# Attention scores contracted over 64 rows, with the heads split over the two halves of the partitions

## The diff under test

The contraction goes from 80 rows to 64 (16 for ALiBi and the maximum, three blocks of 16; the product of the two low halves goes). Heads with `h // 4` even sit in partitions 0 to 63, the others in 64 to 127, and `KX` is there twice. `max_scores` now makes two tiles at once, those of heads `h` and `h + 4`, and takes both banks at its start; `score` issues the products of both halves one behind the other. A mask over 128 rows becomes two over 64 rows each. Maxima come as a pair after each half of a unit's scores instead of one tile after each quarter. The rows of the maxima come back with two transfers instead of one; some expert weights and a small scratch area lie elsewhere.

```diff
+        ID2 = grid(o, 2, P, BF16)
+        MASK2 = grid(o, 2, P, BF16)
-        QX = grid(32 * K, HEADS, T, F16)
-        QROWS = 80
+        QX = grid(32 * K, HEADS // 2, T, F16)
+        def row_half(h):
+            return slice(64 * (h // 4 % 2), 64 * (h // 4 % 2) + 64)
+        def slot_of(h):
+            return 4 * (h // 8) + h % 4
...
-        max_groups = [(tt, h) for tt in range(TT) for h in range(0, HEADS, max_heads(tt))]
-        places = [((TT, i), 2) for i in range(1, 5)] + [((TT + 1, i), 4 if i == 4 else 3) for i in range(5)]
+        max_groups = [(tt, h + a) for tt in range(TT) for h8 in range(0, HEADS, 8) for h in range(h8, h8 + 4, max_heads(tt))
+                      for a in (0, 4)]
+        places = [((TT, i), 2) for i in range(1, 5)] + [((TT + 1, i), 4 if i > 2 else 2) for i in range(5)]
         places += [(("p", i), 6) for i in range(len(proj[1]))]
-        places += [(("u", u, i), 1) for u in range(NU) for i in range(4)]
+        places += [(("u", u, i), 2) for u in range(NU) for i in (1, 3)]
...
-                sp.dma_start(QX[6:7, :, tile], m_dram[:, tile].rearrange("(a h) t -> a h t", a=1)).then_inc(S("m_in"), 16)
+                rows = m_dram[:, tile].rearrange("(g a n) t -> a g n t", a=2, n=4)
+                for a in range(2):
+                    sp.dma_start(QX[64 * a + 6:64 * a + 7, :, tile].rearrange("p (g n) t -> p g n t", n=4),
+                                 rows[a:a + 1]).then_inc(S("m_in"), 16)
...
             def max_scores(tt, h):
-                ring_max.wait_free(pe, key)
+                pair = [(tt, h), (tt, h + 4)]
+                for key in pair:
+                    ring_max.wait_free(pe, key)
+                tile, keys = slice(P * tt, P * tt + P), slice(512 * b, 512 * b + w)
                 for i in range(g):
-                    dst = ring_max.at(key)[:, w * i:w * i + w]
-                    mm(dst, QX[0:QROWS, h + i, P * tt:P * tt + P], KX[0:QROWS, 512 * b:512 * b + w], start=True, stop=True)
-                    ins = mm(dst[:, w - P:w], IDB, MASKQ, start=False, stop=True, skip_group_check=True)
-                ins.then_inc(ring_max.full(key), 1)
+                    dst = [ring_max.at(key)[:, w * i:w * i + w] for key in pair]
+                    for d, (_, first) in zip(dst, pair):
+                        mm(d, QX[row_half(first), slot_of(first) + i, tile], KX[row_half(first), keys], start=True, stop=True)
+                    for c in range(2):
+                        for d, key in zip(dst, pair):
+                            r = row_half(key[1])
+                            ins = mm(d[:, w - P:w], MASK2[r, c, :], ID2[r, c, :], start=False, stop=True, skip_group_check=True)
+                            if i == g - 1 and c == 1:
+                                ins.then_inc(ring_max.full(key), 1)
...
-            def score(u, half, i):
+            def score(u, half):
+                ring_sc.wait_free(pe, key)
+                dst = ring_sc.at(key)
+                first = 16 * G + 8 * half
+                for i in range(2):
+                    h = first + 4 * i
+                    ins = mm(dst[:, i, :], KX[row_half(h), keys], QX[row_half(h), slot_of(h):slot_of(h) + 4, tile],
+                             start=True, stop=j < tt % 4)
+                if j == tt % 4:
+                    for c in range(2):
+                        for i in range(2):
+                            r = row_half(first + 4 * i)
+                            mask = MASK2[r, c, :].rearrange("p (a t) -> p a t", a=1).to_broadcast([64, 4, P])
+                            ins = mm(dst[:, i, :], ID2[r, c, :], mask, start=False, stop=c == 1)
+                ins.then_inc(ring_sc.full(key), 1)
...
-                    for i in range(4):
-                        score(u, i // 2, i % 2)
-                        maxima(("u", u, i))
-                        max_transposes(("u", u, i))
+                    for half in range(2):
+                        score(u, half)
+                        maxima(("u", u, 2 * half + 1))
+                        max_transposes(("u", u, 2 * half + 1))
```

More of the change, by code:

```diff
@@ L234, in sandwich @@
         o += 2 * P
[L235 to L240, removed]
+        ID2 = grid(o, 2, P, BF16)
+        o += 4 * P
+        MASK2 = grid(o, 2, P, BF16)
+        o += 4 * P
         SMALL = at(o, (ARENA - o) // 4)
@@ L262, in sandwich @@
         LT = small(NE, NE)
-        CMP = small(2, NE * NE)
-        QX = grid(32 * K, HEADS, T, F16)
-        QROWS = 80
+        CMP = grid(129 * K, 2, NE * NE)
+        QX = grid(32 * K, HEADS // 2, T, F16)
[3 more added lines that the diff above has]
+            return 4 * (h // 8) + h % 4
         QK_OUT = [[at((96 + 4 * i + 2 * half) * K, 512, F16) for half in range(2)] for i in range(2)]
@@ L274, in sandwich @@
         RDEN = grid(128 * K, 2, 16)
-        EWQ = at(32 * K, HEADS * T, F16).rearrange("p (s b t) -> p s b t", s=HEADS, b=HF)
+        EWQ = at(32 * K, HEADS // 2 * T, F16).rearrange("p (s b t) -> p s b t", s=HEADS // 2, b=HF)
         EW = [[grid((o + 4 * h) * K, KC, D, F16) for h in range(2)] for o in (120, 96)]
-        for b, count in ((0, 4), (1, 2)):
-            EW += [[EWQ[:, KC * (2 * i + h):KC * (2 * i + h + 1), b, :] for h in range(2)] for i in range(count)]
+        EW += [[EWQ[:, KC * (2 * i + h):KC * (2 * i + h + 1), 0, :] for h in range(2)] for i in range(2)]
+        EW += [[grid((o + 4 * h) * K, KC, D, F16) for h in range(2)] for o in (64, 72)]
+        EW += [[EWQ[:, KC * (2 * i + h):KC * (2 * i + h + 1), 1, :] for h in range(2)] for i in range(2)]
         YACC = grid(132 * K, 2, D)
@@ L513, in minus_max_rows @@
                 if tt:
-                    sp.wait_ge(S("m_in"), 16 * tt)
-                sp.dma_start(QX[6:7, :, tile], m_dram[:, tile].rearrange("(a h) t -> a h t", a=1)).then_inc(S("m_in"), 16)
+                    sp.wait_ge(S("m_in"), 32 * tt)
+                rows = m_dram[:, tile].rearrange("(g a n) t -> a g n t", a=2, n=4)
+                for a in range(2):
+                    sp.dma_start(QX[64 * a + 6:64 * a + 7, :, tile].rearrange("p (g n) t -> p g n t", n=4),
+                                 rows[a:a + 1]).then_inc(S("m_in"), 16)
             load_codes(0)
@@ L567, in qk_load @@
                 if key[0] == "k":
-                    for row, half in ((16, 0), (32, 0), (48, 1), (64, 1)):
-                        sp.dma_start(KX[row:row + HD, tokens], k_dram[half][:, tokens]).then_inc(S(f"qx{b}"), 16)
+                    for row, half in ((16, 0), (32, 0), (48, 1)):
+                        for a in (0, 64):
+                            sp.dma_start(KX[a + row:a + row + HD, tokens], k_dram[half][:, tokens]).then_inc(S(f"qx{b}"), 16)
                     return
                 j = key[1]
-                for row, half in ((16, 1), (32, 0), (48, 0), (64, 1)):
-                    src = q_dram[half][P * j:P * j + P, tokens].rearrange("(h d) t -> d h t", d=HD)
-                    sp.dma_start(QX[row:row + HD, 8 * j:8 * j + 8, tokens], src).then_inc(S(f"qx{b}"), 16)
+                for row, half in ((16, 1), (32, 0), (48, 0)):
+                    for a in range(2):
+                        src = q_dram[half][P * j + 64 * a:P * j + 64 * a + 64, tokens].rearrange("(h d) t -> d h t", d=HD)
+                        r = 64 * a + row
+                        sp.dma_start(QX[r:r + HD, 4 * j:4 * j + 4, tokens], src).then_inc(S(f"qx{b}"), 16)
             with nc.allow_non_contiguous_dma(reason="rows of 1 KiB"):
@@ L579, in _ @@
                     ring_d.wait_full(sp, 4 * b + 3)
-                    sp.dma_start(QX[0:16, :, tokens], I["alibi_q"]).then_inc(S(f"qx{b}"), 16)
-                    if b == 0:
-                        sp.dma_start(KX[0:16], I["alibi_k"]).then_inc(S("qx0"), 16)
+                    for a in range(2):
+                        sp.dma_start(QX[64 * a:64 * a + 16, :, tokens], I["alibi_q"][a]).then_inc(S(f"qx{b}"), 16)
+                        if b == 0:
+                            sp.dma_start(KX[64 * a:64 * a + 16], I["alibi_k"]).then_inc(S("qx0"), 16)
                     mine = proj[b][:-1]
@@ L611, in _ @@
             nc.gpsimd.memset(L32[:, 0:LA_N], 0.0).then_inc(S("lora_zero_a"), 1)
[L613 to L622, removed]
+            nc.gpsimd.memset(ID2, 0.0).then_inc(S("cst"), 1)
+            nc.gpsimd.memset(MASK2, 0.0).then_inc(S("cst"), 1)
+            pool.wait_ge(S("cst"), 2)
+            for a in range(2):
+                for c in range(2):
+                    ident, mask = ID2[64 * a:64 * a + 64, c, :], MASK2[64 * a:64 * a + 64, c, :]
+                    nc.gpsimd.affine_select(out=ident, in_=ident, compare_op=ALU.not_equal, fill=1.0, base=64 * c,
+                                            pattern=[[-1, P]], channel_multiplier=1).then_inc(S("masks"), 1)
+                    nc.gpsimd.affine_select(out=mask, in_=mask, compare_op=ALU.is_ge, fill=NEG, base=-64 * c,
```

(37 more changed lines are left out.)

## The computation

```python
qkv = hidden_states @ Wqkv
q = qkv[..., :nH * d].reshape(B, S, nH, d)        # nH = 32, d = 16
k = qkv[..., nH * d:nH * d + d]
v = qkv[..., nH * d + d:]
scores = jnp.einsum('bqhd,bkd->bhqk', q, k) * scale
alibi = slopes[:, None, None] * (pos_k - pos_q)
scores = jnp.where(causal, scores + alibi, NEG_INF)
probs = jax.nn.softmax(scores, axis=-1)
attn = jnp.einsum('bhqk,bkd->bqhd', probs, v).reshape(B, S, H)
return attn @ Wo
```

## The kernel as it stood

| | |
|---|---|
| median of 3 runs | 898.88 us (898.25 to 899.89) |
| the profiled execution | 899.59 us, span 897.8 us |
| TensorE (PE) busy | 754.3 us, 84% |
| VectorE (DVE) busy | 583.3 us, 65% |
| ScalarE (ACT) busy | 472.4 us, 53% |
| L1443, products for the maxima | 256, 71.8 us |
| L1444, their masks | 256, 53.6 us |
| L1547, scores | 160, 57.7 us |
| L1562, weighting | 320, 42.6 us |
| L1129, row maxima on VectorE | 176, 108.1 us |
| L843, exponentials on ScalarE | 80, 80.5 us |

### One profiled run, no edit

How to read it: one execution, slowest core, us unless ns; L and a number is a source line. 1 busy time by engine, 2 the same in 40 slices (tenths; PEclk the granted TensorE clock), 3 DMA queues, 4 the chain that set the end, 5 groups by cost and what they waited for, 6 DMA issues and landing times.

```text
span 897.8 us, 10669 instructions
## 1 busy us (share of the span) xinstructions
PE 754.3 (84%) x4094; PEld 350.4 (39%) x4094; DVE 583.3 (65%) x1010; ACT 472.4 (53%) x640; POOL 4.7 (1%) x11
## 2 busy tenths in 40 slices
PE   0132898999999869999858799999977999999996
PEld 0110333444444334544444334433323444444443
DVE  7689966898885337573577776667766545544433
ACT  5989978999993324442330154554643333333322
POOL 2000000000000000000000000000000000000000
PEclk9999998999999989999976999999988999999999
DMA  9942422234230401141502550000250000000000
GB/s 248 167 100 83 125 71 70 71 122 124 72 93 1 177 14 47 48 72 47 100 1 26 112 128 3 2 1 1 95 188 1 1 12 12 12 1 13 13 12 23
DMA packets 25778, 56.35 MB, mean 63 GB/s; under 512 B 4944, under 2 KB 13104, under 8 KB 23552
## 3 DMA queue, kind: packets, MB, share of 16 engines
q1 hardware_dynamic: 25728, 55.68, 23.9%
HBM read 51.34 MB, written 4.33 MB: 62 GB/s over the span
## 4 chain that ended last, share of the span: by engine, by line
PE 67%; DVE 17%; ACT 7%; issue 4%; DMA 3%; SPq 1%; DVEq 0%; ACTq 0%
PE psum L1303 43%; PE psum L1443 3%; DVE arena L1129 3%; PE psum L1562 3%; PE psum L1480 3%; PE psum L1407 3%; DVE arena L922 3%; ACT arena L667 2%; PE psum L1547 2%; DVE arena L902 2%; DMA arena<-in_codes_attn 2%; PE psum L1294 2%; ACT arena L653 2%; PE psum L1464 1%; PE psum L1444 1%
## 5 line engine op out<-in xcount | busy, mean ns | idle before, releaser
L1303 PE MATMUL psum<-arena 128*128 128x512 f16 (+3 forms) x2096 | 417.3, 359 | 27.4 <-DVE arena L922 14.2
L1303 PEld LDWEIGHTS psum<-arena 128*128 128x128 f16 x2096 | 190.9, 99 | 250.8 <-issue 22.6
L667 ACT ACTIVATE arena<-arena 128x1024 f32<-128x1024 f32 x174 | 170.2, 1048 | 8.6 <-DVE arena L941 8.5
L1129 DVE TENSOR_REDUCE arena<-psum 128x1 f32<-128x512 f32 (+3 forms) x176 | 108.1, 638 | 45.8 <-PE psum L1444 44.0
L843 ACT ACTIVATE arena<-psum 128x1024 f32<-128x1024 f32 x80 | 80.5, 1023 | 65.2 <-PE psum L1549 32.8
L653 ACT ACTIVATE arena<-psum 128x512 f16<-128x512 f32 (+1 forms) x74 | 39.7, 559 | 103.6 <-PE psum L1407 50.4
L1278 DVE TENSOR_TENSOR arena<-arena 128x512 f32<-128x512 f32 x56 | 38.8, 692 | 82.5 <-ACT arena L883 81.8
L922 DVE SCALAR_TENSOR_TENSOR arena<-psum,arena 128x512 f16<-128x512 f32 (+1 forms) x74 | 46.2, 643 | 61.0 <-ACT arena L653 60.8
L883 ACT ACTIVATE arena<-psum,arena 128x512 f32<-128x512 f32 x64 | 42.9, 682 | 73.6 <-PE psum L1303 70.6
L1443 PE MATMUL psum<-arena 80*128 80x128 f16 (+3 forms) x256 | 71.8, 320 | 10.8 <-DVE arena L1129 8.2
L653 ACT ACTIVATE arena<-arena 128x512 f16<-128x512 f32 (+5 forms) x68 | 62.3, 953 | 31.0 <-DVE arena L1057 17.6
(11 more groups left out here) (97 smaller groups left out, 673.1 us busy)
## 6 DMA issues: line engine op xcount, KB each, us to landing
arena<-in_w_e SPq DMA_DIRECT2D x8, 1024.0 KB, 4.9
arena<-in_codes_gu SPq DMA_DIRECT2D x14, 512.0 KB, 7.2
arena<-in_codes_attn SPq DMA_DIRECT2D x8, 512.0 KB, 13.2
arena<-in_x SPq DMA_DIRECT2D x4, 1024.0 KB, 8.0
arena<-q_half SPq DMA_DIRECT2D x32, 128.0 KB, 4.3
arena<-in_scales_gu SPq DMA_DIRECT2D x14, 256.0 KB
arena<-in_codes_down SPq DMA_DIRECT2D x7, 512.0 KB, 6.1
arena<-in_scales_down SPq DMA_DIRECT2D x14, 256.0 KB
```

Of the source, the lines that this page charges most:

```text
L667: nc.scalar.activation(WB[n % 8], WB[n % 8], ACT.Prelu, bias=bias, scale=scale, alpha=slope).then_inc(S("line"), 1)
L1129: V.tensor_reduce(MX[:, tt, h:h + g], ring_max.at(key)[:, 0:g * w].rearrange("p (g w) -> p g w", g=g), AX_X, ALU.max).then_inc(ring_max.fr ...
L1303: ins = mm(dst, l, r, start=(i == 0), stop=(i == len(pairs) - 1))
```

## Expected

The prediction took TensorE's issue to bound the maxima stage before, and the two-bank chain of pairs after. It summed 898.9 + 6 (units with maxima) - 2 (units without) = 903 us, range 886 to 918.

## On the chip

New time over old: 1.0284, so slower.

The changed kernel takes 924.86 us (median of 4 runs, 923.28 to 927.35) beside 899.38 us (median of 4) for the kernel before on the same chip: ratio 1.0284, 95% interval 1.0262 to 1.0306. It is 25.5 us slower. The forecast was 903 us, with a range of 886 to 918.

The account below looks back on a forecast made before the run.

Parts of the forecast that it names:

- right sign: Whole kernel: forecast slower, 903 us; chances 0.55 slower, 0.13 within 0.2%, 0.32 faster.
- the projections before stay about level: Projections ahead of the units: claimed to take about as long as before, so nothing was added to the sum.
- the chain: Maxima stage: each pair waits for both banks, fills, reduces and hands back; 1.9 us at full width, 59 pairs about 112 us.
- 124 us against 118 us: Units with maxima: about 112 us of pairs plus about 12 us of other work, against 118 us before.
- the additional work around the chain: Units with maxima: copies, divisions, transposes of maxima, and units whose other work outlasts the reductions add about 12 us.
- The gain in TensorE's issue: Units with maxima: paired score and maximum products save some 22 us of issue over 29 units, mostly hidden behind the chain.
- The other forecast of a slower kernel: Maxima pairs: if row halves don't run together, each pair's chain grows by 0.3 us, to about 920 us in total.
- They give back 2 us: Last ten units, without maxima: took 30.5 us before and were to get 2 us shorter.
- Masks take no more time: Masks on the scores: twice as many products, but also in pairs, so no added time.
- The opposite forecast, 885 us,: Maxima stage: if the chain overlaps better, TensorE's saving shows and half of VectorE's 33 us idle goes; faster had chance 0.32.

Follow-up runs that it names:

- both 64-row kernels tile by tile: The changed kernel with maxima made tile by tile, 918.41 us; the same with the former kernel's places for maxima before the units, 911.74 us.

## Looking back

### Why the prediction was wrong: right sign, the size and the reach of the two-bank wait mis-judged

- **Main cause.** The change makes the row maxima of two tiles side by side, each in a PSUM bank of its own, and the maxima have only two banks. A pair waits until both have been reduced, fills both, and hands both over, so TensorE fills only while VectorE has no maxima to reduce, and VectorE reduces them only while TensorE can fill nothing more. In the kernel with the former 80 rows, taking both banks at once, with the new order of the work held fixed, cost 26.3 us (933.65 us, 34.2 above the kernel before beside it, against 908.86 us, 7.9 above, for the same kernel tile by tile, one bank waited for and filled at a time). The changed kernel's 25.5 us are thus 7.9 for the coarser order, 26.3 for taking both banks, and 8.7 given back by the 64-row form. Cutting the reductions to every fourth key took 36.4 us off the changed kernel and 16.8 us off the one before.
- **The step "the projections before stay about level" failed.** The forecast gave this stretch, ahead of the units in which scores and weighting are made, nothing. It grew from 60.1 to 74.0 us, 13.9 of the 24.3 us between the two profiled spans. The 80-row kernel with pairs took 73.3 us there and tile by tile, in the same order, 61.1 us, so it is the two banks taken at once again and not the order. I had argued the chain for the units and then not applied it to the stretch ahead of them, where 58 of the 176 tiles are made. At the lower clock level two tiles of 256 columns a head went from every 1.6 us to every 2.48 us, since filling, 1.05 us of it, was no longer hidden.
- **The term "124 us against 118 us" for the units had the right mechanism and was too small.** The units took 128.9 us against 118.2: +10.7 where +6 was forecast. The pairs themselves were sized well: one of full width was forecast at 1.9 us and took 1.96, with 0.15 us for handing back instead of 0.06, and over the trace the 59 pairs come to 104.7 us from first product to last reduction, about 113.5 us with handing back, where 112 was forecast. What was too small is the additional work around the chain: 12 us forecast, about 15 found (128.9 less 113.5). The forecast's list lacked one wait of it: TensorE stood 5.4 us (0.5 before) until ScalarE had copied transposed maxima out of one of the two banks.
- **The gain in TensorE's issue was real and mostly hidden, as forecast.** Two 512-column products of different row halves together took 0.22 us, one product's time. With pairs in both, the 64-row form was 8.7 us faster than the 80-row form (25.5 against 34.2 us above the kernel before), all of it in the units (138.7 to 128.9 us). Of the 22 us of issue that the forecast counted there, less than half came off. The pair's cycle got nothing of it: 1.96 us with the products side by side, 1.90 us with 80 rows one behind the other.
- **The other forecast of a slower kernel, 920 us if the row halves don't run together,** is near the 924.86 us measured, but its mechanism did not occur: they do run together.
- **"They give back 2 us", the units without maxima:** 30.5 to 29.6 us, 0.9 us. TensorE was busy 23.64 us instead of 28.82 there, and little of that came off. VectorE, busy 25.00 us of it, holds more than half of the chain that ended last there.
- **"Masks take no more time" holds only in issue, and not quite.** Four half masks in pairs take 0.11 us where two masks took 0.12. But where the 64-row products for the maxima and their half masks ran one behind the other, the kernel took 918.41 us against 908.86 us for the same order with 80 rows. All of that lies before the units (71.6 against 61.1 us, at a clock of 0.76 against 0.84, which can be up to 7.4 us of it); in the units, where the score products still ran side by side, the two were level (124.1 and 123.9 us).
- **The opposite forecast, 885 us,** supposed that the chain overlaps better than counted. The code leaves little room for it: TensorE issues in order, and the next product for the maxima stands behind a wait for both banks. In the pairs of full width TensorE started the next one only 0.15 us after both reductions had ended.
- **Open:** the share of the clock. The granted clock in the units was 0.97 of full speed after the change, 1.00 before, and 0.80 instead of 0.84 ahead of them, and no run changed the clock alone. An estimate of its most: if everything in both stretches went with TensorE's clock, the part below full speed would be worth 0.20 x 74.0 + 0.03 x 128.9 = 18.7 us after and 0.16 x 60.1 = 9.6 us before, so some 9 of the 25.5 us. The 80-row kernel with pairs, in which TensorE had all its former work, was at about the same clocks (0.80 and 0.96), so what part there is may follow from the waits. Pairs with four banks, which would keep both the double buffer and the products side by side, were not tried: the other banks hold scores, sums and transposes.

The Trainium skill, "TensorEngine Tiling (Array Packing)", section "Gotcha 1: PSUM Pressure", says that different row tiles write to different PSUM banks and that row tiling raises the pressure on them. Here each product of a pair has its own bank, and the price of taking the second from a double buffer was 26.3 us, measured in the 80-row kernel.

### What to carry to other kernels

Before packing two products into TensorE's rows, count the banks: a pair took two here, and to fill one pair while the last is read it would take four (not tried here). If the pair takes both halves of a double buffer, write down the cycle (fill, hand over, reduce, hand back) and multiply it by all the tiles, in every stage where they are made, not only in the one that looks bound. Shorter issue on TensorE is worth little where the hand-over of the buffers sets the pace: of 22 us counted, 8.7 came off here.

### What the runs showed of the hardware

- Two 64-row products of 512 columns, in different row halves and into different banks, held up what followed for 0.22 us together; one such product of 80 rows did for 0.21 us.
- A change between 64-row and 128-row products cost about 0.1 us (a round of three projection products and one tile took 1.13 us against 0.87 us, 0.06 of it a further mask product). From the first 32-column weighting product to the score product behind it the time was 1.00 us with 80 rows and with 64.
- The clock's lower level is half of full speed. Ahead of the units the granted clock was 0.84 of full speed in the kernel before and in the 80-row kernel tile by tile (TensorE busy 46 to 47 us of 60 to 61), 0.80 in both kernels with pairs (46 to 49 us of 73 to 74), and 0.76 in both 64-row kernels tile by tile, though TensorE was busy 56 to 58 us of 72 to 73 there. So these rows don't give a rule by which the clock follows from TensorE's idle time.
- VectorE's reductions took the same time at either level: two of 512 elements 1.29 us at half the clock (at 483.19) and 1.29 us at the full one (at 554.00), both in the changed kernel.
